# Batch 0 of a two-layer kernel: all of x issued at once, B12 multiplied as a high and low part, A21 split during stage 1, weight sums and splits interleaved

## The edit

- ScalarE issues the four pieces of x for batch 0 at once; before, it issued the last two when the first had landed. The first row of A comes in two halves of 128 KB and one load of 256 KB, where it came in four of 128 KB.
- The products with B12 in batch 0 no longer run as fp32 at the head of stage 2, but as three f32r products behind those with B11. B12 is cast by ScalarE during stage 1 and split by VectorE in stage 2. The sum T4 is kept in T1's high place until then.
- A21 is cast and split during stage 1, as soon as four output tiles are there, into the last place of the ring that holds A. So the sixth load of A of batch 1 waits until A21 is used, and x of batch 1 waits for the last split of y instead of the fp32 products.
- VectorE makes weight sums and splits in another order in stage 2, and ScalarE casts T4 in stage 1 of batch 1 and T1 in its stage 2, where it did both in stage 1.

The core of the diff:

```diff
+        a21_hl = nc.alloc_sbuf_tensor_at("a21_hl", [P, 2, KC, P], F32R, offset=ring_at + (RING - 1) * 2 * HK * 4)
...
             def load_x(b):
                 if b == 1:
+                    sp.wait_ge(y_split, OT)
                     sp.wait_ge(a21_split, 1)
-                    sp.wait_ge(b12_used, 1)
                 else:
...
+                        if g == 2 * RING - 1:
+                            sp.wait_ge(a21_used, 1)
...
-            for i in range(4):
-                at = slice(i % 2 * HK // 2, (i % 2 + 1) * HK // 2)
-                sp.dma_start(a_raw[:, i // 2, 1, at],
-                             w_adapt[a_id, 0, :, i * HK // 2:(i + 1) * HK // 2]).then_inc(first_in[i], 16)
-            for m in range(2, 2 * OT):
+            for i in range(2):
+                at = slice(i * HK // 2, (i + 1) * HK // 2)
+                sp.dma_start(a_raw[:, 0, 1, at], w_adapt[a_id, 0, :, at]).then_inc(first_in[i], 16)
...
-            for m in range(RING):
+            for m in range(RING - 1):
                 load_a(1, a_id, m)
             load_x(1)
+            load_a(1, a_id, RING - 1)
             a_next = adapter(2)
...
+                if k < KC:
+                    nc.scalar.copy(w_hl[B12][:, k, 0, :], w_raw[B12][:, k, 1, :]).then_inc(b12_high, 1)
...
             def high_t(op, k):
                 act.wait_ge(t_sum[op - T1], k + 1)
                 if op == T4:
-                    act.wait_ge(b12_used, 1)
-                    act.wait_ge(t_sum[T1 - T1], k + 1)
-                    act.wait_ge(t_sum[T3 - T1], k + 1)
-                nc.scalar.copy(w_hl[op][:, k, half_of(op, 0), :],
-                               w_raw[op][:, k, half_of(op, 1), :]).then_inc(t_high[op - T1], 1)
-
-            def high_a21(b):
-                act.wait_ge(half_done, (b + 1) * 2 * OT)
-                act.wait_ge(y_sum, (b + 1) * OT)
-                nc.scalar.copy(s_hl[:, A21, 0], y_of(0, 1)).then_inc(a21_high, 1)
+                    act.wait_ge(a21_used, 1)
+                    nc.scalar.copy(w_hl[T4][:, k, 0, :], w_raw[T1][:, k, 0, :]).then_inc(t_high[T4 - T1], 1)
+                else:
+                    if op == T1:
+                        act.wait_ge(t_split[T4 - T1], k + 1)
+                    nc.scalar.copy(w_hl[op][:, k, 0, :], w_raw[op][:, k, 1, :]).then_inc(t_high[op - T1], 1)
+
+            def high_a21():
+                act.wait_ge(half_done, RING)
+                act.wait_ge(y_sum, KC)
+                nc.scalar.copy(a21_hl[:, 0], y_of(0, 1)).then_inc(a21_high, 1)
 
...
+                        if o == KC:
+                            high_a21()
...
-                    if b == PLAIN:
-                        high_t(T1 if o < KC else T4, o % KC)
+                    if b == PLAIN and o < KC:
+                        high_t(T4, o)
...
             def stage2_first():
-                high_a21(0)
                 for k in range(OT - 2, K):
                     high_w(k)
                 high_b()
-                for i in range(XP - 1):
+                for i in range(XP):
                     high_x(1, i)
                 for m in range(RING):
                     high_a(1, m)
-                high_x(1, XP - 1)
                 for k in range(KC):
                     high_t(T3, k)
                 weight_of_second(0, 0)
...
+                if b == PLAIN:
+                    for k in range(KC):
+                        high_t(T1, k)
...
-            for i in range(XP // 2):
-                load_first_x(act, i)
-
-            act.wait_ge(x_in[0], 16)
-            for i in range(XP // 2, XP):
+            for i in range(XP):
...
+            def low_b12(k):
+                dve.wait_ge(b12_high, k + 1)
+                dve.wait_ge(t_sum[T1 - T1], k + 1)
+                dve.wait_ge(t_sum[T3 - T1], k + 1)
+                low(w_hl[B12][:, k, 1, :], w_raw[B12][:, k, 1, :], w_hl[B12][:, k, 0, :]).then_inc(b12_split, 1)
...
-            def sums_t(k):
-
-                b21, b22, t1, t2 = (w_raw[op][:, k, 1, :] for op in (B21, B22, T1, T2))
+            def sum_t2(k):
+
                 dve.wait_ge(t_sum[T1 - T1], k + 1)
-                nc.vector.tensor_tensor(t2, b22, t1, ALU.subtract).then_inc(t_sum[T2 - T1], 1)
+                nc.vector.tensor_tensor(w_raw[T2][:, k, 1, :], w_raw[B22][:, k, 1, :], w_raw[T1][:, k, 1, :],
+                                        ALU.subtract).then_inc(t_sum[T2 - T1], 1)
+
+            def sum_t4(k):
+
                 dve.wait_ge(t_sum[T2 - T1], k + 1)
-                nc.vector.tensor_tensor(w_raw[T4][:, k, half_of(T4, 1), :], b21, t2,
+                nc.vector.tensor_tensor(w_raw[T1][:, k, 0, :], w_raw[B21][:, k, 1, :], w_raw[T2][:, k, 1, :],
                                         ALU.subtract).then_inc(t_sum[T4 - T1], 1)
 
...
+                raw = w_raw[T1][:, k, 0, :] if op == T4 else w_raw[op][:, k, 1, :]
+                low(w_hl[op][:, k, 1, :], raw, w_hl[op][:, k, 0, :]).then_inc(t_split[op - T1], 1)
...
+            def low_a21():
+                dve.wait_ge(a21_high, 1)
+                low(a21_hl[:, 1], y_of(0, 1), a21_hl[:, 0]).then_inc(a21_split, 1)
...
+                        if o == KC + 1:
+                            low_a21()
...
-                sums_t(0)
+
+                sum_t3(1)
+                low_b12(0)
+                sum_t3(2)
+                low_b12(1)
+                sum_t3(3)
+                low_b12(2)
+                sum_t2(0)
+                low_b12(3)
+                sum_t2(1)
+                sum_t4(0)
                 low_w(KC)
-                low_a21(0)
-                for k in range(1, KC):
-                    sum_t3(k)
-                    sums_t(k)
-                    low_w(k + KC)
+                sum_t4(1)
+                sum_t2(2)
+                low_w(KC + 1)
+                sum_t4(2)
+                sum_t2(3)
+                low_w(KC + 2)
+                sum_t4(3)
+                low_w(KC + 3)
...
-                            if k % 2 == 0:
+                            if k < KC and k % 2 == 0:
                                 pe.wait_ge(first_in[k // 2], 16)
+                            elif k == KC:
+                                pe.wait_ge(a_in[1], 16)
...
-                for t, bank in ((0, CX), (1, CD)):
-                    if t == 1:
-                        pe.wait_ge(y_sum, OT - 2)
-                    for k in range(KC):
-                        if t == 0:
-                            pe.wait_ge(y_sum, k + 1)
-                            pe.wait_ge(w_diag, diagonals(k))
-                        for run in range(2):
-                            last = nc.tensor.matmul(ps[:, bank + run, 0:Q], x_raw[:, k, t * P:(t + 1) * P],
-                                                    w_raw[B12][:, k, 1, run * Q:(run + 1) * Q],
-                                                    start=(k == 0), stop=False)
-                last.then_inc(b12_used, 1)
                 for k in range(KC):
                     pe.wait_ge(y_split, k + 1)
                     pe.wait_ge(w_split, splits(k))
                     plain(k, y_hl[:, A11], (CC,), (0,), k == 0, False)
                 pe.wait_ge(a21_split, 1)
                 pe.wait_ge(y_sum, OT)
                 for k in range(KC):
-                    last = plain(k, s_hl[:, A21], (CB,), (0,), k == 0, False)
+                    plain(k, a21_hl, (CB,), (0,), k == 0, False)
+                for k in range(KC):
+                    pe.wait_ge(b12_split, k + 1)
+                    plain(k, y_hl[:, A11], (CX,), (1,), k == 0, False)
+                    last = plain(k, a21_hl, (CD,), (1,), k == 0, False)
                 last.then_inc(a21_used, 1)
                 for k in range(KC, K):
+                    if k > KC + 1:
+                        plain(k - 2, y_hl[:, A22], (CB,), (0,), False, False)
                     if k == K - 1:
-                        plain(KC, y_hl[:, A22], (CB,), (0,), False, False)
+                        plain(k - 1, y_hl[:, A22], (CB,), (0,), False, False)
                     pe.wait_ge(y_split, k + 1)
                     pe.wait_ge(w_split, splits(k))
                     last = plain(k, y_hl[:, A12], (CC, CX), (0, 1), False, k == K - 1)
                 last.then_inc(h_done, 1)
-                for k in range(KC + 1, K):
-                    last = plain(k, y_hl[:, A22], (CB,), (0,), False, k == K - 1)
-                last.then_inc(h_done, 1)
+                plain(K - 1, y_hl[:, A22], (CB,), (0,), False, True).then_inc(h_done, 1)
                 for k in range(KC, K):
                     plain(k, y_hl[:, A22], (CD,), (1,), False, k == K - 1)
-                    if k == KC:
+                    if k == KC + 1:
                         turn(0, 0)
```

More of the change, by code:

```diff
@@ L54 @@
 S2, S3, S1, S4 = range(4)
-A21 = S4
 CD, CX, CC, CB = 0, 2, 4, 6
@@ L96, in build @@
         b_hl, b_raw = sb_two("b_hl", [P, 2, D], F32R, "b_raw", [P, 2, D], F32)
+        ring_at = (nc.sbuf_base + 31) // 32 * 32
```

(23 more changed lines are left out.)

## The computation

```python
x = x + einsum('bij,bkj->bik', x, weight[adapter_ids])     # stage 1: 8 batches, 256 tokens, 1024 x 1024
base   = einsum('btd,od->bto', x, W)                       # stage 2, 1024 x 1024
logits = einsum('btd,ed->bte', x, Wr) + bias               # bias: 5.0 at the batch's language id
topw, topi = top_k(logits, 2)
gates  = sum(one_hot(topi, 8) * softmax(topw)[..., None], axis=-1)
h      = einsum('btd,erd->bter', x, A)                     # rank 16, 8 experts
x = x + base + 2 * einsum('bter,bte,eor->bto', h, gates, B)
```

## The kernel as it stood

| | before |
|---|---|
| time, median of 3 | 407.06 us (406.38 to 407.25) |
| profiled execution: its time, its span | 406.17 us, 404.4 us |
| granted TensorE clock | 1.0 |
| PE busy (matmul) | 397.7 us, 98% |
| DVE (VectorE) busy | 289.9 us, 72% |
| ACT (ScalarE) busy | 177.0 us, 44% |
| DMA | 56.08 MB, mean 139 GB/s |
| PE's waits in all of the first 120 us | x by DMA 1.8 us, the memset for warm-up 1.2 us, first split of A 0.8 us |

### Profiler output for the unedited kernel

How to read it: one execution, slowest core, us unless ns; L and a number is a source line. 1 busy time by engine, 2 the same in 40 slices (tenths; PEclk the granted TensorE clock), 3 DMA queues, 4 the chain that set the end, 5 groups by cost and what they waited for, 6 DMA issues and landing times.

```text
span 404.4 us, 7387 instructions
## 1 busy us (share of the span) xinstructions
PE 397.7 (98%) x2718; PEld 373.9 (92%) x2718; DVE 289.9 (72%) x733; ACT 177.0 (44%) x377; POOL 7.1 (2%) x17
## 2 busy tenths in 40 slices
PE   8899999999999999999999999999999999999997
PEld 3798999999988999889998899989999899988996
DVE  2898956799958876587846777487865877658733
ACT  3846534676415453343614455143641545334420
POOL 0032000000000000000000000000000000000000
PEclk9999999999999999999999999999999999999999
DMA  6995303753057430672208631285304743074002
GB/s 194 401 380 226 105 2 101 260 160 105 2 149 252 122 105 2 219 222 88 97 14 277 203 98 39 79 265 177 106 0 144 246 132 104 3 215 150 0 2 104
DMA packets 32147, 56.08 MB, mean 139 GB/s; under 512 B 3696, under 2 KB 8944, under 8 KB 32112
## 3 DMA queue, kind: packets, MB, share of 16 engines
q1 hardware_dynamic: 31536, 54.58, 41.6%
q10 hardware_dynamic: 576, 1.05, 0.9%
HBM read 47.22 MB, written 8.39 MB: 138 GB/s over the span
## 4 chain that ended last, share of the span: by engine, by line
PE 96%; DMA 2%; DVE 1%; ACT 0%; ACTq 0%; issue 0%
PE ps L931 39%; PE ps L848 22%; PE ps L850 14%; PE ps L880 6%; PE ps L860 5%; PE ps L845 4%; PE ps L846 4%; DMA x_raw<-xT 2%; PE ps L895 2%; PE ps L867 0%; DVE out_sb L706 0%; DVE x_hl L554 0%; ACT x_hl L383 0%; DVE a_hl L554 0%; ACTq L246 0%
## 5 line engine op out<-in xcount | busy, mean ns | idle before, releaser
L848 PE MATMUL ps<-x_hl,a_hl 128*128 128x512 f32 x384 | 133.5, 394 | 0.0
L850 PE MATMUL ps<-x_hl,a_hl 128*128 128x256 f32 x464 | 129.1, 278 | 0.0
L554 DVE TENSOR_TENSOR a_hl<-a_raw,a_hl 128x512 fp32r<-128x512 f32 x116 | 77.6, 687 | 22.6 <-ACT a_hl L391 22.6
L931 PE MATMUL ps<-w_hl,s_hl 128*128 128x290 f32 x672 | 93.6, 298 | 0.0
L931 PEld LDWEIGHTS ps<-w_hl,s_hl 128*128 128x128 f32 x672 | 91.2, 189 | 0.0
L850 PEld LDWEIGHTS ps<-x_hl,a_hl 128*128 128x128 f32 x464 | 87.4, 188 | 0.0
L848 PEld LDWEIGHTS ps<-x_hl,a_hl 128*128 128x128 f32 x384 | 72.0, 188 | 16.6
L391 ACT CAST a_hl<-a_raw 128x512 fp32r<-128x512 f32 x116 | 68.5, 618 | 13.1 <-DMA a_raw<-w_adapt 12.8
L931 PE MATMUL ps<-w_hl,y_hl 128*128 128x290 f32 x504 | 70.5, 298 | 0.0
L931 PEld LDWEIGHTS ps<-w_hl,y_hl 128*128 128x128 f32 x504 | 68.2, 189 | 0.3
L437 ACT COPY out_sb<-ps 128x290 f32<-128x290 f32 x56 | 22.5, 402 | 48.1 <-PE ps L931 48.1
(11 more groups left out here) (73 smaller groups left out, 371.5 us busy)
## 6 DMA issues: line engine op xcount, KB each, us to landing
a_raw<-w_adapt SPq DMA_DIRECT2D x116, 256.0 KB, 3.4
x_raw<-xT SPq DMA_DIRECT2D x28, 256.0 KB, 4.0
out<-out_sb SPq DMA_DIRECT2D x14, 384.0 KB, 4.0
early_raw<-w_adapt SPq DMA_DIRECT2D x10, 256.0 KB, 6.8
w_raw<-w_res SPq DMA_DIRECT2D x8, 290.0 KB, 6.3
out<-out_sb SPq DMA_DIRECT2D x16, 128.0 KB, 3.6
w_raw<-w_res SPq DMA_DIRECT2D x8, 162.0 KB, 6.5
x_raw<-xT ACTq DMA_DIRECT2D x4, 256.0 KB, 4.0
```

The source lines that it names most:

```text
L554: return nc.vector.tensor_tensor(to, raw, high.bitcast(F32), ALU.subtract)
L848: nc.tensor.matmul(bank, a_h, x_hl[:, k, :, :].rearrange("p h n -> p (h n)"), start=(k == 0), stop=False)
L850: last = nc.tensor.matmul(bank[:, 0:TOK], a_l, x_hl[:, k, 0, :], start=False, stop=(k == K - 1))
L931: last = nc.tensor.matmul(ps[:, bank + run, 0:Q], y[:, yl, k, :], w_hl[op][:, k, half_of(op, h), run * Q:(run + 1) * Q], start=(start and ...
```

## Expected

The prediction took TensorE to bound the kernel nearly throughout (98% busy). From 407.06 us it took 2.5 for the start and 1.4 for B12, and gave back 0.6 for the gates' chain: 403.8 us, between 402.4 and 405.3.

## Measured

Change in run time: -0.48%.

The changed kernel takes 404.87 us (median of 20 runs, 403.70 to 407.53), the kernel before 406.86 us in the same runs: a ratio of 0.9952, with an interval of 0.9937 to 0.9968, so 2.0 us (1.3 to 2.6) faster. The profiled execution took 404.06 us, with a span of 402.3 us and a granted clock of 1.0; beside the 406.17 us and 404.4 us of before that is 2.1 us less in both. The times of before behind the experiments are other measurements of the same kernel, 406.81 us beside the first four and 407.18 us beside the last four, so a time is best compared within its four, or by its ratio.

What follows compares the result with a forecast made beforehand.

Steps and rivals of the forecast that it cites:

- The fourth piece of x is what all waits for: At the start: issued with the others it lands by 8 us, not cast only at 11.21; gain 2.5 us.
- The new limit: At the start: TensorE's first output tile, 16 passes taking 4.4 us from 6.28, to 10.7 us.
- The B12 products as f32r win 1.4 us: Batch 0 stage 2: 48 f32r matmuls at 0.135 us take 6.5 us where fp32 took 7.83; gain 1.4 us.
- The gates' chain gives back 0.6 us: End of batch 0: VectorE's chain from logits to second gates no longer fits under TensorE's work; 0.6 us lost.
- Later batches only shift: Batches after batch 0: they should only shift, with no gain or loss of their own in the sum.

Runs made afterwards that it cites:

- the first four: Experiments beside the kernel before at 406.81 us: changed kernel unedited 405.01, start alone 404.42, all but the start 407.56, changed with B's split before first gates 404.10.
- the last four: Experiments beside the kernel before at 407.18 us: x alone 404.11, A alone 406.64, start alone with TensorE's program shifted 405.62, changed kernel with it shifted 404.85.

## Review

### Why the prediction was right in its direction and too large in its size

The main cause of the outcome is the start: the fourth piece of x no longer lands late, and TensorE's f32r matmuls begin 2.2 us earlier. With all of x issued at once and nothing else changed, the kernel took 404.11 us against 407.18 (ratio 0.9935, 0.9909 to 0.9961), and with all of the change but the start 407.56 against 406.81 (1.0012, 0.9992 to 1.0031). The whole change took 404.87 against 406.86. Forecast were 3.3 us less, to 403.8 us; measured were 2.0 (1.3 to 2.6), inside the range of 402.4 to 405.3.

**"The fourth piece of x is what all waits for": right, and nearly right in size.** The forecast was a gain of 2.5 us; the f32r matmuls began at 10.98 us in place of 13.21, 2.2 us. The piece was cast at 7.27 us (forecast: landed by 8). The new limit was named rightly, TensorE's own first output tile, but the sum behind it held two errors that cancelled: 16 passes from 6.28 us at 3.29/12 = 0.27 us each. That pace had waits for pieces of A in it (0.52 and 0.29 us ahead of weight loads); with the data there 16 passes stand 3.37 us long ahead of the next matmul (7.61 to 10.98), 0.21 each. And the tile could not begin at 6.28, since the first row of A, issued at 2.64 us, took 4.92 to land. That the end came out near 10.7 was luck. With the A loads alone rearranged the kernel gained nothing (406.64 us, ratio 1.0008).

**What the prediction did not have: the clock behind the old start.** In 41 of 80 executions with the old start the mean granted clock was 0.996 or less, in 4 of 77 with all of x at once, and in the kernel before such executions took 1.2 us longer (407.51 against 406.28 us in the median). The one profile with it shows the clock at 0.5 from about 13.6 to 17.0 us, right behind TensorE's waits for x and for the split behind it (2.14 and 0.79 us). So a part of the 2.0 us is that this fall became rare. With the executions at 0.999 or 1.0 alone the changed kernel stood at 404.51 us in one measurement (17 executions) and 405.01 in the other (12), the kernel before at 406.28 and 406.24: 1.2 to 1.8 us. That the waits bring the clock down is the natural reading of these counts; what sets it off in one execution and not in the next is open.

**"The B12 products as f32r win 1.4 us": right in itself.** 162 f32r matmuls followed each other at 0.135 us, with no wait for a split of B12, as forecast.

**"The gates' chain gives back 0.6 us": right in kind, 0.2 to 0.3 us too small.** That would leave 0.8 us; stage 2 of batch 0 became 30.68 - 30.15 = 0.53 us shorter. The chain is the one named, from the first gates over the split of B and the split of the transposed gates to the second gates: with the split of B moved ahead of the first gates, into VectorE's 1.93 us of idle time, the stage took 29.85 us and the wait ahead of the first low-rank product was gone; the wait of the second transpose for the second gates stayed.

**"Later batches only shift": the step that failed.** They did not. In stage 1 of batch 1 or later a load of A can land late, and TensorE waits for its split. The changed kernel lost 0.57 us in batch 2 in one profile, 1.2 us in batch 1 and 0.3 in batch 4 in another. The small losses in batches 2 and 4 also come without the B12 products in f32r: with only x issued at once they were 0.59 and 0.37 us. The loss of 1.0 to 1.4 us in batch 1 is tied to where TensorE's code is fetched. The B12 products in f32r make TensorE's program longer: 16 more matmul and 16 more weight load records, so 32 instructions. Its code comes by DMA in pieces of 16 KB, one every 14 to 20 us. In batch 1 one such fetch began 6.3 to 8.3 us behind the first matmul in the five profiles with the program placed as before, and 5.9 to 6.6 us in the five with it 32 instructions further on. The order by that start is also the order of the loss:

| fetch began behind the batch's first matmul | profiles | the fetch took | stage 1 of batch 1 |
|---|---|---|---|
| 5.9 to 6.1 us | 4 | 1.5 to 2.2 us | 24.03 to 24.47 us |
| 6.3 and 6.6 us | 2 | 1.4 and 1.3 us | 23.04 and 23.03 us |
| 7.3 to 8.3 us | 4 | 0.9 to 1.0 us | 23.02 to 23.17 us |

With the start alone changed and the warm-up matmuls merely cut smaller so that 32 instructions were added, stage 1 of batch 1 went from 23.02 to 24.47 us, a load of A from 5.1 to 6.4 us, the fetch from 0.94 to 2.2 us, and the time from 404.42 to 405.62 us (ratios 0.9940 and 0.9966, whose intervals touch; beside the 404.11 us with only x issued at once, measured on the same chip, it is 1.5 us more). So the shift can make the loss without VectorE's or ScalarE's new order. With the changed kernel's program shifted by a whole piece against that of before, stage 1 of batch 1 was 23.03 us again and the longest load 4.2 us, but the time stayed at 404.85 us. So the place of the code among the loads is shown as a cause, in one profile each way, and the price to the changed kernel only roughly: with the start alone changed the kernel took 404.42 us, and the whole change, measured beside it, 405.01, so what the B12 products won, 0.5 us in their stage, was lost again. That the fetch delays the load by standing on the same DMA engine is argued from both being long at once, not shown: no view tells the engines apart.

The Trainium skill says in "DMA: Bandwidth & Descriptors", under "Queues, rings and completion order", that each DMA engine goes round the queues it has work for, one packet at a time; that fits a fetch and a load that are slow together. In "Runtime: NRT & Kernel Launch", under "Instruction fetch mechanics", it says that programs are refilled in 16 KiB blocks of 256 instructions, and that crossing into the next is "mostly hidden". The block size agrees with the rows (21 packets, 0.34 MB, for 2 x 2718 TensorE records before; 22 and 0.36 MB for 2 x 2734 after). No row of this case names a wait of TensorE for its code; the cost seen is in the data that comes beside it. Idle stretches of 0.3 us with no releaser ("issue") stand in several stages, so the rows do not rule such a wait out.

What stays open: the loss varies between executions (stage 1 of batch 1 was untouched in one of the two profiles of the changed kernel), so its mean size is only bounded by the medians; where the small losses of batches 2 and 4 come from; and why one store in the first profile took 1.08 us to issue in place of 0.43.

### What to carry to other kernels

When a kernel waits at its start for the last of several loads (here 2.2 us), issue them all before anything is awaited, and work out the new start from the landing of each operand and from the pace of rows without waits, not from the old one's average. Look at the granted clock of every execution too: a wait at the start may cost more than its own length, in some executions and not in others (here 1.2 us in half of them), and a single profile can miss it. When work ahead of a chain on another engine is removed or moved, follow that chain again: a split that once filled idle time (here B's, 1.1 us) may now stand in it. And where TensorE is the limit with loads just in time, a few dozen instructions more or less upstream can cost as much as they win (here 32 instructions made one stage 1.4 us longer): compare the landing times of loads and the length of equal stages, not just the stage that was changed, and shift the program alone to see if that is the cause.

### What the runs showed of the hardware

- Code is loaded by DMA among the data: a 16 KB packet on the instruction queue took 0.94 us in one place and 2.2 us in another, and the slowest load of A of 256 KB in that stretch 5.1 and 6.4 us.
- Behind waits of 2.14 and 0.79 us, with four passes between them, TensorE's granted clock was 0.5 (1.2 GHz) for some 3.4 us: 256-column f32r matmuls came every 0.21 us, and every 0.12 us at 1.0 (2.4 GHz). Behind waits of 1.75 and 0.79 us in another execution it stayed at 1.0.
- A pass of a plain fp32 matmul of 256 columns takes 0.21 us when nothing is awaited (16 in 3.37 us); 48 f32r matmuls of 290 columns stand for 6.5 us, the 16 plain fp32 ones of 290 columns that they replace for 7.83 us.
